# A decoder layer on one core: more fills, a full-depth bias product and another order of the first loads

## The diff under test

The fills go from 20 to 26. The load of the bias row is issued third, behind the tokens and the first weights, and waits for VectorE to clear the whole tile `row` (128 x 408 floats); `one` and `gap_bias` are cleared in full by GpSimd. The self-attention's three bias products then contract over 128 rows, of which all but the first are zero, instead of over one. TensorE does the first queries ahead of the second bias product, and VectorE forms `xd` ahead of the gap bias.

```diff
-WARM = 20
+WARM = 26
...
-            sp.dma_start(row[0:1, 0:ROW["out_b"][0]], rows[0:1, 0:ROW["out_b"][0]]).then_inc(in_bias, 16)
             sp.dma_start(xw[:, PROJ_W:], x_t_w[:, PROJ_W:]).then_inc(in_xt, 16)
             sp.dma_start(xw[:, 0:2 * P], x_t_w[:, 0:2 * P]).then_inc(in_w, 16)
+            sp.wait_ge(row_clear, 1)
+            sp.dma_start(row[0:1, 0:ROW["out_b"][0]], rows[0:1, 0:ROW["out_b"][0]]).then_inc(in_bias, 16)
...
+            pool.memset(one[:, :], 0.0).then_inc(gap_clear, 1)
+            pool.memset(gap_bias[:, :], 0.0).then_inc(gap_clear, 1)
+            pool.wait_ge(gap_clear, 1)
             pool.memset(one[0:1, :], 1.0).then_inc(pads, 1)
...
             def self_bias(dst, src):
-                pe.matmul(dst[:, 0:S], one[0:1, :], src.unsqueeze(1).broadcast_to([1, QT, P]),
+                pe.matmul(dst[:, 0:S], one[:, :], src.unsqueeze(1).broadcast_to([P, QT, P]),
                           start=True, stop=False, skip_group_check=True)
...
-            self_bias(bank[0], rw("in_b")[0:1, 0:P])
-            pe.wait_ge(bias_ready, 1)
-            self_bias(bank[1], gap_bias[0:1, :])
+            self_bias(bank[0], rw("in_b")[:, 0:P])
             pe.wait_ge(in_xt, 16)
             pe.wait_ge(in_w, 16)
             queries(0)
+            pe.wait_ge(bias_ready, 1)
+            self_bias(bank[1], gap_bias[:, :])
             pe.wait_ge(xd_ready, 1)
...
-            self_bias(bank[7], rw("in_b")[0:1, 0:P])
+            self_bias(bank[7], rw("in_b")[:, 0:P])
...
             dve.memset(ident_b[:, :], 0.0).then_inc(warm_ready, 1)
+            dve.memset(row[:, 0:ROW["out_b"][0]], 0.0).then_inc(row_clear, 1)
             dve.memset(kx[:, 0, :, :].rearrange("p a n -> p (a n)").bitcast(F32), MINUS_ONE_TWICE).then_inc(kx_base[0], 1)
+
+            dve.wait_ge(in_xt, 16)
+            dve.tensor_tensor(xd, xw[:, PROJ_W + S:], xw[:, PROJ_W:PROJ_W + S], ALU.subtract).then_inc(xd_ready, 1)
...
+            dve.wait_ge(gap_clear, 2)
             dve.tensor_tensor(gap_bias[0:1, :], with_rel[0:1, 1, :], with_rel[0:1, 0, :], ALU.subtract)\
                 .then_inc(bias_ready, 1)
-            dve.wait_ge(in_xt, 16)
-            dve.tensor_tensor(xd, xw[:, PROJ_W + S:], xw[:, PROJ_W:PROJ_W + S], ALU.subtract).then_inc(xd_ready, 1)
```

More of the change, by code:

```diff
@@ L201, in decoder_layer @@
         out_done = sem("out_done")
+        row_clear, gap_clear = sem("row_clear"), sem("gap_clear")
         warm_ready, kx_base = sem("warm_ready"), [sem(f"kx_base{b}") for b in range(B)]
```

## The program it belongs to

```python
def _L0_attn_ref(query, in_proj_weight, in_proj_bias, rel_pos_keys, out_w, out_b):
    t, b, e = query.shape                      # 2, 256, 128
    qkv = jnp.einsum('tbe,fe->tbf', query, in_proj_weight) + in_proj_bias
    q, k, v = jnp.split(qkv, 3, axis=-1)
    q = q * scaling
    q, k, v = (heads(q), heads(k), heads(v))   # 16 heads of 8
    rel_k = rel_pos_keys[dist][:, :, :D]
    scores = jnp.einsum('btd,bsd->bts', q, k) + jnp.einsum('btd,tsd->bts', q, rel_k)
    probs = jax.nn.softmax(scores, axis=-1)
    attn = jnp.einsum('bts,bsd->btd', probs, v)
    attn = attn.transpose(1, 0, 2).reshape(t, b, e)
    return jnp.einsum('tbe,oe->tbo', attn, out_w) + out_b
...
x = _layernorm(x + _L0_attn_ref(x, ...))
x = _layernorm(x + _L0_xattn_ref(x, ctx_1024, ctx_1024, mask_1x1xSxS2_ik0, ...))
x = _layernorm(x + _L0_ffn_ref(x, ...))        # 8 experts of 512, top 2, and a shared one
```

## Where the time went without the edit

| what | value |
|---|---|
| time, median of 3 | 146.7 us (146.56 to 147.13) |
| the profiled execution's own time | 147.16 us |
| its span in the trace | 145.4 us |
| PE busy | 133.4 us (92%) |
| DVE busy | 111.3 us (77%) |
| ACT busy | 109.5 us (75%) |
| POOL busy | 60.0 us (41%) |
| PE's share of the chain that ended last | 78% |
| granted TensorE clock, mean | 0.992 |

### One profiled run, no edit

How to read it: one execution, slowest core, us unless ns; L and a number is a source line. 1 busy time by engine, 2 the same in 40 slices (tenths; PEclk the granted TensorE clock), 3 DMA queues, 4 the chain that set the end, 5 groups by cost and what they waited for, 6 DMA issues and landing times.

```text
span 145.4 us, 3445 instructions
## 1 busy us (share of the span) xinstructions
PE 133.4 (92%) x1112; PEld 85.3 (59%) x1114; DVE 111.3 (77%) x328; ACT 109.5 (75%) x218; POOL 60.0 (41%) x107
## 2 busy tenths in 40 slices
PE   7997978879999999999979999899999999999940
PEld 6774544434333333333424369899788888899920
DVE  6283679897698888888897174979988878878883
ACT  0516776897778878887869997997898898999800
POOL 8555861165858958694985720201000000000031
PEclk9999999999999999999999999999999999999996
DMA  3970345926401353524332000340025000000002
GB/s 93 247 287 0 123 116 141 292 72 125 103 12 67 86 143 90 149 77 135 87 109 77 2 0 5 107 187 0 0 87 208 0 0 0 5 0 2 2 0 72
DMA packets 10339, 12.02 MB, mean 83 GB/s; under 512 B 2817, under 2 KB 6610, under 8 KB 10322
## 3 DMA queue, kind: packets, MB, share of 16 engines
q1 hardware_dynamic: 9458, 11.73, 27.3%
q10 hardware_dynamic: 864, 0.08, 0.4%
HBM read 10.48 MB, written 1.06 MB: 79 GB/s over the span
## 4 chain that ended last, share of the span: by engine, by line
PE 78%; DVE 7%; issue 6%; POOL 3%; ACT 2%; POOLq 1%; DVEq 0%; ACTq 0%
PE bank L1090 17%; PE bank L1114 15%; PE bank L965 11%; PE bank L942 6%; PE bank L950 6%; PE bank L921 4%; PE bank L799 3%; DVE region_j L1315 3%; PE bank L792 2%; PE bank L805 2%; PE bank L783 2%; PE bank L775 2%; PE bank L983 1%; POOL rstd L458 1%; PE bank L855 1%
## 5 line engine op out<-in xcount | busy, mean ns | idle before, releaser
L1315 DVE CUSTOM_DVE_ANT_0 region_j<-bank,mbias 128x512 bf16<-128x512 f32 x64 | 41.5, 688 | 8.0 <-PE bank L921 7.3
L695 ACT ACTIVATE region_p<-bank 128x512 f32<-128x512 f32 x64 | 34.8, 597 | 7.6 <-PE bank L950 7.0
L1090 PE MATMUL bank<-x_parts,split 128*128 128x256 f32 (+1 forms) x156 | 31.7, 329 | 0.0
L1114 PE MATMUL bank<-h_parts,split 128*128 128x256 f32 (+1 forms) x156 | 30.7, 325 | 0.0
L458 POOL TENSOR_TENSOR rstd<-vare,row 128x2 f32<-128x2 f32 x6 | 5.0, 830 | 51.2 <-DVE vare L1261 51.1
L1090 PEld LDWEIGHTS bank<-x_parts,split 128*128 128x128 f32 x156 | 23.7, 189 | 3.2 <-issue 0.8
L1114 PEld LDWEIGHTS bank<-h_parts,split 128*128 128x128 f32 x156 | 23.7, 190 | 2.5
L474 POOL TENSOR_TENSOR split<-raw,split 128x512 fp32r<-128x512 f32 x18 | 22.9, 1276 | 1.0 <-ACT split L583 0.7
L965 PE MATMUL bank<-region_p,vx 128*16 128x256 f32 x256 | 19.2, 383 | 0.4 <-ACT region_x L617 0.2
L600 ACT ACTIVATE region_m<-bank,col 128x256 f32<-128x256 f32 (+1 forms) x26 | 13.5, 555 | 3.5 <-PE bank L1090 3.4
L1476 DVE TENSOR_TENSOR h_parts<-region_p,h_parts 128x512 fp32r<-128x512 f32 x18 | 12.3, 690 | 4.2 <-ACT h_parts L610 4.0
(11 more groups left out here) (176 smaller groups left out, 202.7 us busy)
## 6 DMA issues: line engine op xcount, KB each, us to landing
raw<-w SPq DMA_DIRECT2D x18, 256.0 KB, 2.8
region_p<-weights SPq DMA_DIRECT2D x8, 256.0 KB, 3.6
heads<-region_p SPq DMA_DIRECT2D x2, 384.0 KB, 2.7
kx<-heads SPq DMA_DIRECT2D x12, 64.0 KB
region_p<-ctx_w SPq DMA_DIRECT2D x1, 640.0 KB, 6.0
kx<-heads SPq DMA_DIRECT2D x12, 48.0 KB
region_m<-mask SPq DMA_DIRECT2D x1, 512.0 KB, 6.7
region_x<-x_t_w SPq DMA_DIRECT2D x1, 256.0 KB, 2.7
```

What stands on the lines that cost most here:

```text
L695: act.activation(pt[:, (2 * r + s) % (2 * GH), 512 * j:512 * j + 512], a_bank(("T", r, j, s))[:, :], ACT.Exp, scale=HEAD_SCALE).then_inc(a ...
L1090: mm = pe.matmul(bank[s % 4][:, cols], lhs[2 * o][:, w], rhs[:, b:b + n, :].rearrange("p b n -> p (b n)"), start=(k == 0), stop=(k == 2))
L1114: mm = pe.matmul(down_bank(g)[:, 0:width], lhs[2 * o + 1][:, (hc + i) * P:(hc + i + 1) * P], rhs[:, s % SLOTS, i * width:(i + 1) * width], ...
L1315: dve.tensor_tensor_reduce(junk[:, n % 4, :], v_bank(("S", r, q, s))[:, :], mbias[:, q, :], 1.0, LOWEST, ALU.add, ALU.max, rowmax[:, 2 * b ...
```

## Measured

The kernel now needs 0.69% less time.

The changed kernel took 146.17 us (median of 13 runs, 145.56 to 147.79) against 147.0 us for the kernel before (13 runs, 146.51 to 147.72). The ratio is 0.9931, interval 0.9908 to 0.9954: 0.7% faster, about 1.0 us (147.0 x 0.0069). With all 13 runs of each the means are 147.08 and 146.24 us, 0.8 us apart.

What follows compares the result with a forecast made beforehand. The prediction took TensorE's own order at half speed to bound the kernel's start; transposes 1.0 us sooner, most of it reaching the end, gave 145.8 us, range 144.9 to 147.0 us.

Steps and rivals of the forecast that it cites:

- TensorE's own order at half speed set the pace: Kernel start: TensorE, slow until about 10 us, sets the pace; four query products take 1.22 us early, 0.61 us later.
- Full speed 3 to 5 us sooner: TensorE at the start: 26 fills to about 3.97 us, then 128-row products, bring full speed some 3 to 5 us sooner.
- The late bias row would hold the queries to 5.3 us: Bias row issued about 0.9 us later, landing at 4.3 to 4.8 us; queries begin at about 5.3 us, no sooner.
- the forecast's own terms: After queries begin at about 5.3 us: queries, second bias and key difference at 0.6 us each, key difference at about 7.0 us.
- Transposes 1.0 us sooner: Transposes of the attention's result start at about 10.5 us instead of 11.51 us, 1.0 us less on the path.
- VectorE's result would be the last to come: Before the transposes: VectorE's attention result, near 10.4 us, arrives last, after keys ending at about 9.4 us.
- The saving reaches the end: From first scores on, steady stages keep their lengths, so most of the microsecond should reach the kernel's end.
- The price of the other side, 147.3 us: Rival at the start: engine slow as long as now, late bias delays everything by 0.6 us, 147.3 us; no separate chance.

Runs made afterwards that it cites:

- the second trace of the changed kernel: The changed kernel run again unaltered, on the chip of the old-order kernel: median 146.23 us against 146.84 us before; the traced run took 145.81 us.

## Looking back

### Why the prediction was right

The main cause of the 1.0 us is that TensorE reaches full speed at about 5 us of the trace instead of between 9 and 10 us (before, the product of the cross-attention's keys that starts at 8.79 us is still slow with 1.64 us, the residual's at 10.27 us is fast with 0.61 us), and it takes both the longer fills (the products of a cleared tile at the start, 26 for 20) and the full-depth bias products for that in most runs. With the bias products one row deep again, and all else of the change kept, the median was 148.87 us where the kernel before took 147.27 us on the same chip; with 20 fills instead of 26, and all else kept, it was 147.41 us; with neither, only the new order of loads and products left, it was 149.34 us, 1.5% slower than the kernel before (interval 1.1 to 1.9%). With the 26 fills and the full-depth products but the loads and products in the order of the kernel before it was 146.45 us against 146.84 us on its chip, 0.36% faster than before (ratio 0.9964, interval 0.9945 to 0.9983). That full speed comes late where a part is missing was seen in two traces: at about 8.3 us with 20 fills, at about 13.9 us with the new order alone. The five runs of the kernel with one-row products from 148.80 us up were not traced; that they too are late in reaching full speed is inferred from their times.

**TensorE's own order at half speed set the pace.** Held. Four query products took 1.22 us before and 0.61 us after, at a granted clock of 1.00 in both, so only the durations show it. The 20 fills of 128 columns took 2.31 us, 1.1 columns in a nanosecond, which is the 1.2 GHz level; the queries after the change run at the 2.4 GHz level. The Trainium skill's page "TensorE: Matmul & The Clock Gate", section "What's actually happening", says that the array starts at half its clock and is released after a sustained busy stretch, at a moment that changes from run to run of the same kernel. The trace of the changed kernel agrees on the release, with the fills slow and the queries at 4.93 us fast. That of the new order alone agrees less: TensorE was busy without a gap from 4.24 us on and slow until about 13.9 us, so the busy stretch did not bring the release by itself. The single times fit the changing moment, without showing it: the kernel that had the change with one-row bias products took 146.33 us in one run and 148.80 to 149.66 us in five.

**Full speed 3 to 5 us sooner.** Held: at about 5 us in both traces of the changed kernel, against a keys' product still at 1.64 us (1.12 after) when it started at 8.79 us.

**The late bias row would hold the queries to 5.3 us.** A little pessimistic: VectorE read the row from 4.18 us on and TensorE from 4.29 us, where a landing at 4.3 to 4.8 us was forecast, and the queries started at 4.93 us, 0.29 us sooner than before. In the second trace of the changed kernel they started at 5.09 us, and in two others with this order of loads TensorE used the row only from 4.54 us on. The key difference ended at about 6.4 us (5.81 + 0.61), where about 7.0 us was forecast; the forecast's own terms, 5.3 us and three of 0.6 us, give 7.1 us.

**Transposes 1.0 us sooner.** The mechanism was right, the sum too small for the traced runs: the chain of work that ended last puts their start at 10.09 us instead of 11.51 us, 1.42 us sooner, and their end 1.57 us sooner. Two terms were mis-sized. The load of the cross-attention's context and its weights landed at 8.04 us and not at 8.6 us, while the keys behind it took 1.12 us and not 0.75 us; together they end at 9.21 us instead of the 9.4 us forecast. The earlier landing does not need the new order: with 26 fills in the kernel before and nothing else changed the load had landed when the keys started at 8.12 us. And full depth shortened the products themselves, which the sum did not have: the bias product ahead of the transposes takes 0.43 us of the chain instead of 0.62 us, the transposes 0.23 us instead of 0.38 us, 0.34 us in all. The array was at full speed in both places, so this part of the traced gain is not a matter of reaching full speed sooner.

**VectorE's result would be the last to come.** Missed. It was ready at 9.75 us, and the transposes came behind keys, residual and bias product at 10.09 us. The path is now a load: the chain waits 5.63 us for the context from its issue at 2.40 us, and then takes TensorE's order. With a part of the change missing VectorE's result was the last to come: the transposes waited for it for 1.12 us with 20 fills, and for 0.28 us in the run of 146.33 us with one-row bias products.

**The saving reaches the end.** Held: from the first scores of the cross-attention to the end the traces show 125.5 us before and 125.5 us after.

**The price of the other side, 147.3 us.** This was the forecast's case of an engine that stays slow as long as before, with a late bias row on top. The mechanism exists and was undersized. The new order alone took 149.34 us: the late bias row costs little, but in that trace the array stayed slow until about 13.9 us, 4 us longer than before, and each product in between took twice its time.

The forecast was 0.9 us less, 145.8 us; it came out at 0.8 us by the medians and 1.0 us by the ratio, 146.17 us in all, although the traced path moved by 1.57 us: the traced run of the kernel before lies 0.16 us above its median, that of the changed one 0.61 us below its own. So a part of the closeness is luck. The forecast's path ended in VectorE's result near 10.4 us; that came at 9.75 us, and a load and shorter products, which the sum had otherwise, took its place. What the untraced runs did is not seen, so how the medians split between the array's speed and the landing of the load stays open. It stays open, too, why the changed kernel had four runs of 12 from 146.90 to 148.84 us, on the chip where its fills and full-depth products in the order of the kernel before had none above 146.79 us. For the highest of them the mean granted clock is lower, 0.976 against 0.986 to 0.997 in the other eleven. The changed kernel leaves TensorE idle for 0.36 to 0.42 us between the fills and the late bias row, the kernel with the order of before does not; that this gap is the reason was not tested. Nor was the number of fills separated from the idle gap that fewer of them leave.

### What to carry to other kernels

At the start of a short kernel, look at the duration of one and the same product early and late: a factor of two at a granted clock of 1.00 says that the array isn't at full speed yet, and in this kernel one-row products, and too few fills or the idle gap that they leave, were what to change. Bring fills up to the moment when the first operand lands, and give bias products their full depth from a cleared tile; the new order of loads and products was worth at most about 0.4 us at the transposes, 10.19 against 10.58 us on one chip (0.2 us of it a clear that held the first load in the kernel with the order of before). By the medians on that chip it was worth 0.2 us (146.23 against 146.45), and by the means of all runs nothing (146.58 against 146.44). Without the rest it made the kernel 1.5% slower. Look at single times and not only at a median or one trace, for a kernel that is fast in the profile can be slow in five runs of six.

### What the runs showed of the hardware that was not expected

- A product that is one row deep is not cheaper than one of full depth. At full speed two passes of 256 columns took 0.69 us with one row and 0.60 us with 128, and the transposes behind them 0.44 us and 0.38 us. With 26 fills alone, one row deep and fast, it was 0.69 us and 0.44 us again. The kernel before, PE and its weight loads (PEld) in the timeline:

```profile
10.81 0.29 PEld L805 LDWEIGHTS bank<-row,one 1*128 1x128 f32 x2
10.81 0.69 PE L805 MATMUL bank<-row,one 1*128 1x256 f32 x2
11.43 0.20 PEld L783 LDWEIGHTS bank<-col,region_p 128*128 128x128 f32 x2 [0.33 <-issue]
11.44 0.44 PE L783 MATMUL bank<-col,region_p 128*128 128x128 f32 x2
```

The changed kernel:

```profile
9.38 0.30 PEld L810 LDWEIGHTS bank<-row,one 128*128 128x128 f32 x2
9.49 0.60 PE L810 MATMUL bank<-row,one 128*128 128x256 f32 x2
9.81 0.26 PEld L788 LDWEIGHTS bank<-col,region_p 128*128 128x128 f32 x2
9.92 0.38 PE L788 MATMUL bank<-col,region_p 128*128 128x128 f32 x2
```

Next to the one-row product the weight load starts with the product it serves; at full depth it starts 0.11 us ahead of it, under the product before.

- TensorE can be busy without a gap and stay slow. With the new order alone, 20 fills and one-row bias products, it was busy for all of 5.2 to 13.0 us and slow up to about 13.9 us. With the same order and fills but full-depth bias products, of which 127 rows are zeros, it was fast from about 8.3 us, and the median was 147.41 instead of 149.34 us (six runs each, 146.91 to 147.88 and 148.61 to 150.12 us).
